# Merging three program blocks between a first attention and a layer of experts: layer norm by batch halves, four heads copied on chip, residual stored before the experts

## The chip, the cores and the metric

The kernel runs on one NeuronCore of a Trainium2 chip. The metric is the device time of one execution in microseconds (us). The engines are TensorE (PE, with its weight loads shown as PEld), VectorE (DVE), ScalarE (ACT), GpSimd (POOL) and SyncE (SP, which here only issues DMAs). Each runs its own instruction list in order; semaphores order them against each other.

## What is computed

Two layers on x of shape (2, 512, 256), all in float32. Batch b is rows 512 b to 512 b + 511; there are 1024 tokens.

```python
xn = layernorm(x)
x = x + attention0(xn)   # 16 heads of 128, causal, biases
      + ffn0(xn)         # gated mixture of 32 small experts, one mask per batch
xn = layernorm(x)
x = x + attention1(xn)   # 16 heads of 16, alibi positions, causal, biases
      + moe(xn)          # 8 experts of width 512, the best 2 for each token
```

In `moe`, a router (256 to 8) gives softmax weights; each token goes to its two best experts, `hidden = silu(gate) * up`, `y = hidden @ down`, and the outputs are summed with the two weights.

## The kernel before

**Numbers in two parts.** Where precision matters, a value is held as a high part in float32r and the rest as a low part; `mm3` (L32 to L36) makes a product of three matmuls, high by high (L34), and the two mixed ones (L35, L36). So each result that leaves PSUM and is an operand later takes one ACT instruction (high part) and one DVE instruction (low part).

**Blocks.** The program is four `nc.Block()`s; at the end of each all engines meet. Block 1 (L498) is the first layer norm, the first projections and the gated FFN. Block 2 (L780) is the first attention in 8 iterations of 2 heads by 2 batches: units u = 0 to 3, of which u // 2 is the batch. Each iteration also projects the next pair of heads; the last one (L957, `project=False`) doesn't. The output projection of batch 0 falls into unit 2 of its iteration, that of batch 1 into unit 0 of the next, and for the last pair it stands behind all iterations (L958 on PE, L1076 on DVE). At the end of block 2 POOL splits the weights of the second layer into high and low parts (L842 to L866).

**Block 3** (L1180) is the second layer norm and projections, over all 8 row tiles at once. `layer_norm` (L141): DVE takes statistics of all tiles (L155, L158), ACT a root (L176), DVE a reciprocal and the 8 normalised row tiles (L165), PE turns them (L188), ACT and DVE store high and low parts (L180, L171). Then PE makes 8 results of Q and K (each 6 matmuls of 512 columns), the router's logits (12 matmuls of 512), and 4 results of V (each 12 matmuls of 256). SP stores Q and K by m (the half of the 16 heads) to DRAM (`head_rows`, L1191) and loads heads 0 and 1 from there (`load_head`, L1151: 8 DMAs of 64 KB, and one of positions, L1162). POOL clears and sets rows (L1205 to L1215) and adds the output bias to the residual `xs` (L1218).

**Block 4** (L1399) is the second attention and the experts. 32 units (`unit`, L1396): a head and a batch; scores for the maxima (L1467), DVE maxima (L1732), the maxima turned (L1488) and copied into `q_rows` by ACT (L1650), then scores transposed (L1504), exponentials on ACT (L1658) and probabilities by V (L1520) some units behind. Units 0 and 1 are heads 0 and 1 of batch 0, units 2 and 3 those of batch 1. DVE runs the router's steps `route(u)` behind the maxima of unit u; `count` (L1471) on PE and the copy of its result (L1813, in `route(5)`) lie at unit 4 to 5: `turn_max(5)` waits for that copy. When `route(11)` and `route(13)` are done POOL scatters the tokens to `moe_rows` (L1438). ACT issues the loads of `w_gate_up` at every third unit.

Then come 23 expert tiles (gate and up L1577, hidden turned L1588, down L1597, result on DVE L1893). Into the first six tiles a list `TAIL` (L1388) puts the end of the attention, one entry behind each third of a tile; its last four entries ("sum", in tiles 4 and 5) are the attention's output projection, added to `xs` by DVE (L1870). Only then POOL stores `xs` to the output (L1443, 4 DMAs of 256 KB), waits for it, and adds the results of the tiles to the output rows by indirect accumulating DMAs (L1451), each waiting for the one before. There are 8 result buffers.

The order of the work is written out by hand, engine by engine.

## Time and profile before

| | us |
|---|---|
| median of 3 runs | 769.59 (768.72 to 771.51) |
| the profiled execution | 774.1 |
| its span, first to last instruction | 772.3 |
| PE busy | 687.2 (89%) |
| DVE busy | 415.7 (54%) |
| ACT busy | 321.7 (42%) |
| POOL busy | 229.1 (30%) |

The profile divides the span into 40 slices of 19.3 us. The row of PE is at 9 nearly everywhere but around slices 22 to 25 (425 to 483 us), where it is 7, 3, 8 and 8, and in the last slice, where it is 1. The granted TensorE clock (1.0 is 2.4 GHz, 0.5 is 1.2 GHz) falls in the same places. By time the program is: block 1 to about 78 us, the first attention to 433, block 3 to 475, the second attention to 608, the experts to the end.

### The profile page before, as it was taken

To read this page: it belongs to the slowest core of one execution; us is meant where nothing else is said; L and a number is where in the kernel's file an instruction comes from. 1 tells how busy PE (TensorE), PEld (TensorE's weight loads), DVE (VectorE), ACT (ScalarE), POOL (GpSimd) and SP (SyncE) were. 2 spreads that over 40 slices of the span, in tenths; PEclk is the share of its full clock that TensorE was granted. 3 is DMA by queue.
4 is the path that set the end of the run, shared out by engine and by line. 5 is a ranking of instruction groups with operands and counts; after the bars stand their busy time and mean duration, and the time that the engine had idled before them with its cause. 6 is when DMAs were issued, how large, how long until landed. Compare 5 with 4: busy or idle time off the path is not lost. (4 is left out here: it accounts for less than half of the span.)

```text
span 772.3 us, 12637 instructions
## 1 busy us (share of the span) xinstructions
PE 687.2 (89%) x3946; PEld 539.3 (70%) x3946; DVE 415.7 (54%) x1171; ACT 321.7 (42%) x725; POOL 229.1 (30%) x324
## 2 busy tenths in 40 slices
PE   4778899999999999999997388899799999999991
PEld 3677788888888888889887265566466567666661
DVE  6544566665666666666665754767366253322220
ACT  2303545555554555555455131456266522222210
POOL 6400516153252615325223830004400001333332
PEclk9979999999999999999999779599699999999997
DMA  9202841001010100100000025267664001233321
GB/s 301 73 0 67 260 200 42 15 22 33 0 54 0 41 14 16 38 0 14 0 0 1 7 94 194 70 176 219 184 170 134 1 15 62 55 48 49 57 40 22
DMA packets 30369, 53.80 MB, mean 70 GB/s; under 512 B 5686, under 2 KB 20438, under 8 KB 28792
## 3 DMA queue, kind: packets, MB, share of 16 engines
q1 hardware_dynamic: 24776, 38.71, 17.0%
q0 software_dynamic: 4400, 6.18, 4.6%
q10 hardware_dynamic: 1152, 8.39, 3.2%
q8 instruction: 22, 0.36, 0.2%
q14 instruction: 19, 0.16, 0.1%
HBM read 39.59 MB, written 13.67 MB: 69 GB/s over the span
## 5 line engine op out<-in xcount | busy, mean ns | idle before, releaser
L294 POOL TENSOR_SCALAR probs<-probs,recip 128x512 f32<-128x512 f32 (+3 forms) x128 | 65.8, 534 | 207.0 <-DVE recip L278 207.0
L1577 PE MATMUL bank<-w_gate_up,tile_T 128*128 x184 | 86.9, 594 | 0.0
L257 ACT ACTIVATE probs<-bank,neg_max 128x512 f32<-128x512 f32 (+3 forms) x128 | 66.5, 526 | 40.7 <-DVE neg_max L272 38.1
L272 DVE CUSTOM_DVE_ANT_0 bank<-bank,mask_row 128x512 f32<-128x512 f32 (+3 forms) x128 | 60.6, 515 | 33.4 <-PE bank L36 31.8
L1732 DVE CUSTOM_DVE_ANT_0 bank<-bank,mask_row 128x512 f32<-128x512 f32 (+3 forms) x128 | 59.0, 523 | 34.2 <-PE bank L1467 34.0
L431 DVE SCALAR_TENSOR_TENSOR qk_T_lo<-bank,biases,qk_T_hi 128x512 fp32r<-128x512 f32 x64 | 47.4, 748 | 37.3 <-ACT qk_T_hi L428 37.3
L240 PE MATMUL bank<-ident,probs 128*128 128x128 f32 x320 | 46.5, 276 | 17.2 <-DVE probs_T_lo L284 14.8
L264 ACT ACTIVATE probs_T_hi<-bank 128x512 fp32r<-128x512 f32 (+1 forms) x96 | 47.1, 530 | 32.0 <-PE bank L240 32.0
L428 ACT ACTIVATE qk_T_hi<-bank,biases 128x512 fp32r<-128x512 f32 x64 | 44.1, 690 | 36.8 <-PE bank L36 36.0
L284 DVE TENSOR_TENSOR probs_T_lo<-bank,probs_T_hi 128x512 fp32r<-128x512 f32 (+1 forms) x96 | 54.2, 592 | 6.8 <-ACT probs_T_hi L264 6.8
L1451 POOL DMA_INDIRECT out_x<-expert_out,expert_out_id x23 | 35.7, 1553 | 72.1 <-DMA out_x<-expert_out,expert_out_id 56.7
L240 PEld LDWEIGHTS bank<-ident,probs 128*128 128x128 f32 x320 | 36.7, 140 | 28.3 <-DVE probs_T_lo L284 21.9
L34 PE MATMUL bank<-xnorm_T_hi,qk_w_hi 128*128 128x512 f32 x128 | 55.4, 433 | 0.0
L35 PE MATMUL bank<-xnorm_T_lo,qk_w_hi 128*128 128x512 f32 x128 | 51.4, 402 | 0.0
L36 PE MATMUL bank<-xnorm_T_hi,qk_w_lo 128*128 128x512 f32 x128 | 51.3, 401 | 0.0
L1577 PEld LDWEIGHTS bank<-w_gate_up,tile_T 128*128 128x128 f32 x184 | 31.4, 190 | 23.2 <-issue 23.0
L1650 ACT ACTIVATE q_rows<-bank 10x512 fp32r<-10x512 f32 x32 | 18.8, 586 | 64.5 <-PE bank L1488 64.5
L1658 ACT ACTIVATE probs_T<-bank 128x512 f32<-128x512 f32 (+1 forms) x96 | 43.6, 526 | 3.1 <-PE bank L1504 2.5
L1467 PEld LDWEIGHTS bank<-k_rows,q_rows 66*128 66x128 f32 x128 | 24.1, 212 | 29.6 <-issue 21.6
L1597 PE MATMUL bank<-w_down,hidden_T 128*128 x184 | 43.6, 380 | 1.1 <-ACT hidden_T L1703 1.1
L1520 PE MATMUL bank<-probs_T,v 128*32 128x512 f32 (+3 forms) x256 | 43.7, 465 | 0.0
L1597 PEld LDWEIGHTS bank<-w_down,hidden_T 128*128 128x128 f32 x184 | 34.5, 190 | 13.1 <-issue 9.4
(275 smaller groups left out, 1719.9 us busy)
## 6 DMA issues: line engine op xcount, KB each, us to landing
w_gate_up<-in_w_gate_up ACTq DMA_DIRECT2D x8, 1024.0 KB, 5.8
qk_raw<-in_w_qk SPq DMA_DIRECT2D x16, 256.0 KB, 2.7
w_down<-in_w_down SPq DMA_DIRECT2D x4, 1024.0 KB, 14.1
q_rows<-head_rows SPq DMA_DIRECT2D x64, 64.0 KB
k_rows<-head_rows SPq DMA_DIRECT2D x64, 64.0 KB
moe_rows<-blank SPq DMA_DIRECT2D x1, 2967.0 KB, 13.0
tile_rows<-moe_rows SPq DMA_DIRECT2D x23, 129.0 KB, 2.1
v_raw<-in_w_v SPq DMA_DIRECT2D x8, 256.0 KB, 2.7
```

Of the source, the lines that this page charges most:

```text
L34: pe.matmul(out, a_hi, b_hi, start=start, stop=False, **kw)
L35: pe.matmul(out, a_hi, b_lo, start=False, stop=False, **kw)
L36: return pe.matmul(out, a_lo, b_hi, start=False, stop=stop, **kw)
L240: mm = pe.transpose(self.t_bank[n][:, at:at + P], self.probs[u % 2][:, P_AT[q] + kt * P:P_AT[q] + (kt + 1) * P], ident[:, :])
L257: act.activation(self.probs[u % 2][:, P_AT[q]:P_AT[q] + (q + 1) * P], SCORE_BANK[q], ACT.Exp, bias=self.neg_max[:, u % 2, q:q + 1], scale= ...
L272: dve.tensor_tensor_reduce(SCORE_BANK[q], SCORE_BANK[q], mask_row[:, S - (q + 1) * P:S], -1.0, FLT_MAX, ALU.add, ALU.min, self.neg_max[:, ...
L284: dve.tensor_tensor(self.pt_lo[u % self.slots][:, at:at + w], self.t_bank[n][:, 0:w], self.pt_hi[u % self.slots][:, at:at + w].bitcast(F32 ...
L294: pool.tensor_scalar(row, row, self.recip[:, u % 2, q:q + 1], 1.0, ALU.mult, ALU.mult)\
L431: return dve.scalar_tensor_tensor(qk_T[1][:, k, u, :], bank[:, :], bias_col((BQ0, BK0)[k], j, u % 2), qk_T[0][:, k, u, :].bitcast(F32), AL ...
L1577: mm = pe.matmul(GU_BANKS[k % 2][h][:, :], x_T[k % 2][:, c, :], w1_all[:, bass.ds(e, 1), c, h * INNER:(h + 1) * INNER] .rearrange("p o n - ...
L1597: mm = pe.matmul(Y_BANK[:, 0:D], hid_T[k % 2][:, ic, :], w2_all[:, bass.ds(e, 1), ic, :].rearrange("p o n -> p (o n)"), start=ic == 0, sto ...
L1732: dve.tensor_tensor_reduce(SCORE_BANK[q], SCORE_BANK[q], mask_row[:, S - (q + 1) * P:S], -1.0, FLT_MAX, ALU.add, ALU.min, neg_max[:, u % 2 ...
```

## The change

Blocks 2, 3 and 4 become one block: each engine goes on when its own semaphores allow it. Inside it

- the second layer norm and the projections go by batch halves. Statistics of batch 0 move into unit 2 of the last iteration of the first attention, its root and rows into unit 3; PE turns them before the last output projection. Batch 1 follows between the projections of batch 0;
- POOL's split of the second layer's weights moves into the last two iterations; its 32-row clearing of `q_rows` goes, and the rest waits until all rows are normalised;
- heads 0 to 3 are copied from `qk1` in SBUF to `q_rows` and `k_rows` without DRAM; the first two by batch halves. The stores to `head_rows` move from SP's to POOL's queue;
- the two V results of batch 1 and the turned logits come behind the first scores, and `route(k)` moves behind the maxima of unit k + 1 (but `route(0)`);
- the residual (with its bias) is stored at the start of the second attention; the four sums of the output projection are copied to `xs` and added to the output by accumulating DMAs, in the chain of the tiles' results;
- buffers are allocated in another order, so that the new ones don't overlap those in use.

```diff
@@ copies of heads, in place of load_head of all heads from DRAM
+            for tile, k in tiles:
+                part = n // 2 if k == 0 else n % 2
+                if head < DIRECT:
+                    source = qk1[part][rows, k, m, at].bitcast(F32)
+                else:
+                    source = scratch[k, part, head * HD1:(head + 1) * HD1, at]
+                sp.dma_start(tile[group, slot, at].bitcast(F32), source).then_inc(done, 16)
@@ sync
+            for b in range(B):
+                for k, tile in enumerate((q4, k4)):
+                    sp.wait_ge(ring1_free, low_count(b, 0, k))
+                    for head in range(2):
+                        load_head(sp, head, first_loaded[head] if b == 0 else rows_loaded[head], half(b), ((tile, k),))
+                if b == 0:
+                    sp.wait_ge(stored_alibi, 32)
+                    sp.wait_ge(k4_set, 1)
+                    for head in range(2):
+                        load_position(sp, head, first_loaded[head])
+            for head in range(2, DIRECT):
+                load_head(sp, head, rows_loaded[head])
+                load_position(sp, head, rows_loaded[head])
@@ gpsimd
+                    if u == 3 and project and not more:
+                        split1_high(pool)
+                    if not project:
+                        split1_low(pool, u)
...
+            pool.wait_ge(split1, 4 * DC)
+            pool.wait_ge(ring_full, LAST_OUT + 2)
+            pool.wait_ge(rows1_done, NT)
             pool.memset(k4[4 * HD1:96, :, :].bitcast(F32), 1.0).then_inc(k4_set, 1)
-            pool.memset(q4[4 * HD1:96, :, :].bitcast(F32), 0.0).then_inc(rows_cleared, 1)
...
+            for m in range(DC):
+                for k in range(2):
+                    pool.wait_ge(ring1_free, low_count(1, m, k))
+                    for which in range(2):
+                        pool.dma_start(scratch[k, which, m * P:(m + 1) * P, :], qk1[which][:, k, m, :].bitcast(F32))\
+                            .then_inc(stored_rows[m], 16)
+            for t in range(NT):
+                pool.tensor_tensor(xs[:, t, :], xs[:, t, :], out_bias[:, 1, :], ALU.add).then_inc(biased1, 1)
+            for n in range(4):
+                pool.dma_start(out[2 * n * P:(2 * n + 2) * P, :].rearrange("(t p) d -> p t d", p=P),
+                               xs[:, 2 * n:2 * n + 2, :]).then_inc(out_stored, 16)
...
                     if k:
-                        pool.wait_ge(y_added, 16 * k)
+                        pool.wait_ge(y_added, 16 * added_at(k))
...
+                    for n in sums_behind(k):
+                        pool.wait_ge(out_added, n + 1)
+                        pool.wait_ge(y_added, 16 * (added_at(k) + 1 + sums_behind(k).index(n)))
+                        pool.dma_start(out[2 * n * P:(2 * n + 2) * P, :].rearrange("(t p) d -> p t d", p=P),
+                                       xs[:, 2 * n:2 * n + 2, :], accum_op=ALU.add).then_inc(y_added, 16)
@@ tensor, behind the last iteration of the first attention
-            project_out(1, PAIRS - 1, RING0 + RING * (PAIRS - 1) + 4)
+            turn_rows(0)
+            project_out(1, PAIRS - 1, LAST_OUT)
...
+            pe.wait_ge(xt1_low, DC)
+            for m in range(DC):
+                for k in range(2):
+                    project_qk1(0, m, k)
+            turn_rows(1)
+            for part in range(2):
+                project_v1(0, part)
+            pe.wait_ge(xt1_low, 2 * DC)
+            for m in range(DC):
+                for k in range(2):
+                    project_qk1(1, m, k)
...
+                pe.wait_ge(ring1_free, QK_USES[1][-1] + 1)
                 scores(0)
+                first_v()
                 scores(1)
+                pe.wait_ge(ring1_free, V_USES[1][-1] + 1)
                 turn_max(0)
@@ scalar
+                    if not project and u == UNITS - 1:
+                        root(0)
@@ vector
+                    if not project and u == 2:
+                        variance(0)
+                    if not project and u == UNITS - 1:
+                        normal_rows(0)
...
+            turned_rows_low(0)
+            add_out(1, LAST_OUT)
+            for k in range(2):
+                dve.wait_ge(ring_free, LAST_OUT + k + 1)
+                for n in range(2):
+                    statistics(TS + 2 * k + n)
+            variance(1)
+            for k in range(2):
+                low_qk1(0, 0, k)
+            normal_rows(1)
...
                 for u in range(UNITS1):
                     maxima(u)
-                    route(u)
+                    if u == 0:
+                        first_v()
+                        dve.wait_ge(logits_copied, 1)
+                        route(0)
+                    elif u >= 2:
+                        route(u - 1)
...
                 def add_sum(n):
                     dve.wait_ge(sums_ready, n + 1)
-                    rows = xs[:, 2 * n:2 * n + 2, :]
-                    dve.tensor_tensor(rows, TAIL_BANK[:, :].rearrange("p (t d) -> p t d", d=D), rows, ALU.add)\
+                    dve.wait_ge(out_stored, 64)
+                    dve.tensor_copy(xs[:, 2 * n:2 * n + 2, :], TAIL_BANK[:, :].rearrange("p (t d) -> p t d", d=D))\
                        .then_inc(out_added, 1)
```

## Rows read from the trace of the kernel before

**Rows 1.** Windows: us, busy us and instructions by engine, PE clock, DMA share, GB/s.
```profile
432.70:451.90 19.20, 5.46 (x17) 3.06 (x16) 17.50 (x31) 3.89 (x6) 16.93 (x15) 0.55 0.03 7
...
474.60:488.00 13.40, 7.46 (x29) 4.93 (x29) 7.06 (x29) 3.96 (x7) 0.20 (x1) 0.67 0.59 201
488.00:504.00 16.00, 15.98 (x65) 10.73 (x66) 12.33 (x49) 5.84 (x12) 0.00 (x0) 0.53 0.21 55
541.90:546.10 4.20, 0.02 (x1) 0.02 (x1) 0.00 (x0) 0.06 (x1) 0.20 (x1) 0.74 0.54 152
546.10:556.90 10.80, 10.80 (x46) 7.47 (x48) 4.89 (x20) 3.22 (x7) 7.80 (x8) 0.50 0.67 199
```

**Rows 2.** Groups by line, 432 to 476 us: busy, mean ns, idle before.
```profile
L165 DVE TENSOR_SCALAR token_rows<-x_rows,mean_var,std 128x256 f32<-128x256 f32 x8 | 10.5, 1377 | 0.0
...
L1206 POOL MEMSET q_rows<- 32x4096 f32 x1 | 3.5, 3536 | 0.0
...
L176 ACT ACT_TABLE_LOAD x1 | 1.3, 1283 | 5.0 <-PEq L780 5.0
```

**Rows 3.** The same instruction in block 1: duration in ns, minimum, median, maximum.
```profile
L165 DVE TENSOR_SCALAR xnorm<-x_rows,mean_var,std x8: 412/712/1431, 8.6 to 13.8; 128x256 f32<-128x256 f32 x8
```

**Rows 4.** Timeline of PE, block 2's end and block 3: start, duration, idle before.
```profile
427.68 0.28 PE L36 MATMUL bank<-probs_T_hi,v_rows_lo 128*128 128x128 f32 x1
429.62 0.35 PE L34 MATMUL bank<-o_w_hi,attn_T_hi 128*128 128x256 f32 x1 [1.67 <-issue]
...
432.45 0.28 PE L36 MATMUL bank<-o_w_hi,attn_T_lo 128*128 128x256 f32 x1
...
464.53 0.40 PE L34 MATMUL bank<-xnorm_T_hi,router_hi 128*8 128x512 f32 x1
...
467.07 0.40 PE L36 MATMUL bank<-xnorm_T_hi,router_lo 128*8 128x512 f32 x1
```

**Rows 5.** Timeline of PE in the second attention.
```profile
475.97 0.87 PE L1467 MATMUL bank<-k_rows,q_rows 66*128 66x512 f32 x4 [1.32 <-PEq L1180]
...
492.16 1.38 PE L1467 MATMUL bank<-k_rows,q_rows 66*128 66x512 f32 x4
...
505.47 0.60 PE L1488 MATMUL bank<-ident,max_columns 128*10 128x128 f32 x4 [0.48 <-DVE counts L1813]
...
546.08 1.54 PE L1467 MATMUL bank<-k_rows,q_rows 66*128 66x512 f32 x4 [4.23 <-DMA k_rows<-alibi_rows]
```

**Rows 6.** Timeline of DVE, at the router's second step.
```profile
486.36 0.22 DVE L1793 TENSOR_REDUCE router_scalars<-router_work 128x8 f32<-128x64 f32 x1 [4.70 <-ACT router_work L1679]
```

**Rows 7.** The page's group of the maxima.
```profile
L1732 DVE CUSTOM_DVE_ANT_0 bank<-bank,mask_row 128x512 f32<-128x512 f32 (+3 forms) x128 | 59.0, 523 | 34.2 <-PE bank L1467 34.0
```

**Rows 8.** SP's issues of head rows: durations in ns; one issue in the timeline.
```profile
L1158 SPq DMA_DIRECT2D k_rows<-head_rows x64: 303/420/906, 465.1 to 584.8; - x64
...
532.94 0.31 SPq L1162 DMA_DIRECT2D k_rows<-alibi_rows  x1
```

**Rows 9.** Timeline of DVE in the experts: results of the 5th and last tile.
```profile
652.04 0.47 DVE L1893 TENSOR_SCALAR expert_out<-bank,tile_rows 128x256 f32<-128x256 f32 x1
...
757.11 0.47 DVE L1893 TENSOR_SCALAR expert_out<-bank,tile_rows 128x256 f32<-128x256 f32 x1
```

**Rows 10.** Timeline of POOL: last residual store, first and last accumulating DMA.
```profile
657.70 0.71 POOL L1443 DMA_DIRECT2D out_x<-x_rows  x1 [2.63 <-DVE x_rows L1870]
661.08 1.69 POOL L1451 DMA_INDIRECT out_x<-expert_out,expert_out_id  x1 [2.67 <-DMA out_x<-x_rows]
...
764.67 1.54 POOL L1451 DMA_INDIRECT out_x<-expert_out,expert_out_id  x1 [3.14 <-DMA out_x<-expert_out,expert_out_id]
```

**Rows 11.** The page's DMA issues: KB each, us from issue to landing.
```profile
head_rows<-qk_hi SPq DMA_DIRECT2D x4, 512.0 KB, 3.1
...
out_x<-x_rows POOLq DMA_DIRECT2D x4, 256.0 KB, 2.6
...
out_x<-expert_out,expert_out_id POOLq DMA_INDIRECT x23, 3.8
```

1064 lines of the change are left out of this document (568 added, 496 removed).

## The prediction

> **What bounds the kernel now.** I read the windows first, then the timeline of each engine inside the poor ones, then what each idle time waited for. Three places have room.
>
> The first is block 3. From 432.7 to 451.9 us PE has 5.46 us of work in 19.2 us, DVE is busy for 17.5, and the clock is at 0.55, so for the most part at the lower level of 1.2 GHz [rows 1]. PE waits for the layer norm. Its worst term is the eight normalised row tiles: 10.5 us at 1377 ns each, with POOL's clearing of `q_rows` (3.5 us) beside them [rows 2]. The same instruction took as little as 412 ns in block 1 [rows 3]. PE's last product of the attention starts at 427.68, its first score of the second attention at 475.97 [rows 4, 5].
>
> The second is the start of the second attention: from 474.6 to 488.0 PE is busy 7.46 of 13.4 us, then it is full for 16 us at a clock of 0.53 [rows 1]. DVE stood still for 4.70 us before the router's second step, which wants an exponential of ACT's [rows 6].
>
> The third is the end. The results of the tiles are added to the output one DMA after the other. The first one starts at 661.08, behind the last store of the residual at 657.70; the last starts at 764.67, so a link takes (764.67 - 661.08) / 22 = 4.71 us [rows 10]. The last result was on its way out of DVE at 757.11 [rows 9]. So the end waits for the chain, and the chain for its late start.
>
> In between PE is full, but for one more hole of 4.2 us at 541.9, a late load of head rows, with 10.8 us at half the clock behind it [rows 1, 5].
>
> **Part 1, up to the first score.** PE's matmuls of 512 columns start 0.231 us apart at the full clock (467.07 - 464.53 over 11), those of 256 columns 0.123 (432.45 - 429.62 over 23) [rows 4]. In the new order PE has between the last product by V and the first score: 16 transposes (at most 0.12 each, 2.0), the last output projection (24 of 256: 2.95), eight results of Q and K (48 of 512: 11.1), V of batch 0 (24 of 256: 2.95), the router (12 of 512: 2.8). Sum 21.8 us. The other half of V and the turned logits come behind the first score.
>
> What it waits for: statistics of batch 0 fall into a pause of DVE in unit 2, and cost unit 3 some 0.2 us. The root in unit 3 brings ACT's table load of 1.28 us [rows 2] in front of the last high part; I take 0.5 us of it on the path (between 0 and 1.3), as PE has three quarters of its products to make before it needs that part. So the last product by V ends at 427.96 + 0.5 = 428.5. Then DVE makes a reciprocal and four row tiles at 0.41 us before the low part of the last attention output, which is queued behind them and which the output projection wants: PE idles for 0.9 us between and beside its transposes. The rows of batch 1 need that projection added, statistics of four tiles, a root and again four rows; all that runs while PE makes the first results of Q and K, and I find PE 0.5 us early for them. The first score then comes at 428.5 + 21.8 + 1.4 = 451.7 instead of 475.97: 24.3 us earlier. The clock should stay at 1.0 up to there, since no pause of PE is longer than 1 us.
>
> Here a rule of the Trainium skill bears on one term. The trace shows the rows at 1377 ns beside the memsets and at 412 ns at best [rows 2, 3]; it doesn't show why. The skill (SBUF — State Buffer, "SBUF: two separate sides") says that DVE in a two-port mode and GpSimd take one pair of ports in turn, each for a whole instruction. By it the price falls to 0.41 us for all eight, since POOL's memsets now wait for the rows. If the slow ones had another cause, four rows would stay at 5.5 us instead of 1.65, twice on PE's path.
>
> What hides the moved parts. The split of the weights (POOL) goes into pauses of two iterations in which POOL waits for DVE's reciprocals; without that cover it would cost the length of its pieces. The clearing of 32 rows of `k_rows` (3.5 us, as rows 2 have it for `q_rows`) starts with the last normalised row at about 439.6 and ends at 443; the positions are issued at about 445. Copies of heads: an issue takes 0.42 us [rows 8], 0.46 with the pause. The first 16 start at 437, when the first low part is done, so they end with the positions at 445; with landing that is 447, 4 us before the first score. Copies within SBUF are in no row; between nothing and twice the landing of 3.1 us of a store of 512 KB [rows 11] they stay hidden. The second halves end at 452 to 453 and head 2 at 457.5; they are wanted at about 458 and 466. The eight stores to `head_rows` move from SP to POOL, 0.7 us of issue each by the residual's stores [rows 10]; nobody wants them before head 4. Behind them POOL has the bias and four stores of the residual; it is done by about 462, long before the scatter and before the weight loads of unit 3 wait for it. Removed block ends: under 1 us each, part of the 24.3.
>
> **Part 2, the start of the second attention.** V of batch 1 and the logits add 2.95 + 0.7 = 3.7 us behind the first score. Against that, the maxima of unit 2 no longer stand behind the wait of 4.70 us [rows 6]; they are made in it, and `route(2)` too comes later, so that the maxima of unit 3 follow the router's second step at once. Followed, the scores of unit 4 come 14.7 us behind the first ones instead of 492.16 - 475.97 = 16.2 [rows 5]: 1.5 us gained, between 3.7 lost and 2 gained. PE is half idle there as before, so I let the clock fall to 0.5 again for as long as before.
>
> A wait is added: `turn_max(5)` on PE waits for the copied counts, which now stand behind the maxima of unit 6. These are 4 x 0.523 = 2.1 us [rows 7], and the steps of `route(5)` some 0.6; the wait was 0.48 [rows 5]. All of PE's list is queued behind it: 2.2 us lost (0 to 3.3).
>
> Up to the experts: 24.3 + 1.5 - 2.2 = **23.6 us**, if the hole at 541.9 stays as it is. The scatter comes one unit later against the loads of heads, which can shift the hole but hardly remove the traffic.
>
> **Part 3, the end.** All in the time of the trace of before. The chain now starts with the first result and keeps up until the result of tile 4 (652.04 + 0.47 + 0.2 = 652.7 [rows 9]). From there to the start of the last link are 18 links of 4.71 = 84.8 and four new links of d: 737.5 + 4 d. The last result is ready at 757.11 + 0.47 + 0.1 = 757.7 [rows 9]. So PE and not the chain sets the end if d is up to 5.05. An accumulating direct DMA of 256 KB is in no row. Below: the plain store's link, 661.08 - 657.70 = 3.4. Above: two links of the indirect ones of 128 KB, 9.4. Between: behind its 1.54 us on POOL an indirect one needs 3.8 - 1.54 = 2.3 us; a plain store of 256 KB needs 2.6 - 0.7 = 1.9 [rows 10, 11]. With 1.9 to 4.5 behind 0.7 of issue and 0.9 between links, d is 3.5 to 6.1; I take the middle, 4.8, as both kinds have the same size in rows of 1 KB. Then the last link starts at 757.7 instead of 764.67: **7.0 us** (3.1 at 6.1, and 10.4 lost at 9.4).
>
> **The sum.** 23.6 + 7.0 = 30.6 us off a span of 772.3, so 741.7; with the 1.8 us around the span 743.5 instead of 774.1. The profiled execution lies 4.5 us above the median of 769.59, from which I count: **739.0**.
>
> **Rivals.**
> (a) *Late copies.* The head load that made the hole had its last DMA issued at 532.94, and PE started at 546.08: 13.1 us [rows 5, 8]. Here 4 MB of stores run beside the copies. With 13.1 us head 2 would be there at 470.6 and the second half of head 0 at about 465: 4 to 7 us, 743 to 746. Against it: then there was the scatter beside.
> (b) *The pause at the counts pulls the clock down.* 10.8 us at half the clock, as behind 541.9, cost 5.4: 744.5. For it: that hole was 4.2 us long, this one 2.7, and PE has just come out of a slow stretch.
> (c) *The chain stays the bound,* d of 6 to 9.4: 743 to 756.
> (d) *More than forecast.* The hole at 541.9 goes with its slow stretch: 4.2 + 5.4 = 9.6, so 729.5. Or the clock doesn't fall at the start of the attention: at most 16 - 12.3 = 3.7 us, where DVE becomes the bound [rows 1]: 735.
> (e) *The rows stay slow* (above): 3.9 + 3.4 us back, 746.
> (f) *Slower than before.* The four accumulating stores in the chain: everything is eaten when 737.5 + 4 d lies 23.6 us behind 764.67, at d = 12.7 us, and it is slower by 0.5% from 13.6. That is above the top of my bounds.
>
> **How the numbers follow.** Forecast (735 to 743) 0.42; (a) 0.12; (b) 0.10; (c) 0.12; (d) 0.16; (e) 0.04; (f) with what I overlook 0.04. The range 727 to 755 leaves out the far ends of (c) and (d), and (f). A measurement tells about 0.5% (3.8 us) from no change: faster 0.95, same 0.02, slower 0.03.
>
> **What would show it.** Part 1: normalised rows at 0.4 us, PE nearly full from 430 to 452, the first L1467 near 452 with the clock at 1.0. Part 2: an idle time of 2.5 to 3 us of PE in front of `turn_max(5)` and none of 4.7 of DVE at the router. Part 3: the first accumulating DMA right behind the first tile's result, the next in step with the tiles, direct ones near 5 us, the last one directly behind the last result. It would be wrong if d were over 6, if loads of heads made PE wait, or if the first attention's last iteration grew by more than 1 us.

## The result, and the profile after

The changed kernel takes 745.98 us in the median of 4 runs (744.97 to 748.85). The kernel before takes 770.55 beside it (768.72 to 771.53). The ratio is 0.969, with a 95% interval of 0.9654 to 0.9725: 24.6 us faster. The forecast was 739.0, the range 727 to 755. The time lies 7 us above the forecast, at the places where rivals (a) and (b) stood.

The page after: the first row is PE's busy share in 40 slices of 18.6 us, then its granted clock, then the DMA engines' share.

```profile
PE   5598899999999999999998894899899999999993
PEclk9789999999999999999999995579999999999997
DMA  9203931001010100100000057536773022433331
```

The trough of slices 22 to 25 in the kernel before (7, 3, 8 and 8) has become one deep slice, the 25th (447 to 466 us), at 4, with an 8 and a low clock behind it. It doesn't stand in the second layer norm any more. It stands in the first units of the second attention.

The timeline of PE: start, duration, and in brackets the idle time before and what ended it. These rows answer to [rows 4] and [rows 5]; the scores for the maxima, L1467 there, are L1087 here, and the turned maxima, L1488 there, are L1108.

```profile
421.21 0.35 PE L34 MATMUL bank<-o_w_hi,attn_T_hi 128*128 128x256 f32 x1 [0.30 <-issue]
...
441.77 0.80 PE L1087 MATMUL bank<-k_rows,q_rows 66*128 66x512 f32 x4
445.96 0.79 PE L1087 MATMUL bank<-k_rows,q_rows 66*128 66x512 f32 x4
457.57 1.51 PE L1087 MATMUL bank<-k_rows,q_rows 66*128 66x512 f32 x4 [10.06 <-DMA k_rows<-qk_lo]
...
481.87 1.01 PE L1108 MATMUL bank<-ident,max_columns 128*10 128x128 f32 x4 [2.88 <-DVE counts L1435]
...
526.42 0.90 PE L1087 MATMUL bank<-k_rows,q_rows 66*128 66x512 f32 x4 [2.51 <-DMA k_rows<-alibi_rows]
```

From the last output projection to the first score PE needs 20.6 us, where it needed 46.4. Then it waits 10.06 us for a copy of head 0, and at 481.87 for the counts. The late load of [rows 5] is there again at 526.42, with 2.51 us instead of 4.23.

From these rows, and from DVE's last result and the span's end, the difference can be set out by stretch. "Turn n" is the start of `turn_max(n)` on PE. The last column is what the prediction had.

| stretch, profiled executions | before | after | difference | forecast |
|---|---|---|---|---|
| start of the span to the start of the last product by V | 427.7 | 419.3 | -8.4 | +0.5 |
| from there to the first score | 48.3 | 22.5 | -25.8 | -24.8 |
| first score to turn 5 | 29.5 | 40.1 | +10.6 | +0.7 |
| turn 5 to turn 31 | 97.0 | 97.2 | +0.2 | 0 |
| turn 31 to the last result | 154.6 | 154.6 | 0 | 0 |
| last result to the end | 15.2 | 11.1 | -4.1 | -7.0 |
| sum | 772.3 | 744.8 | -27.5 | -30.6 |

The sum comes near the forecast only because a gain of 8.4 us that I hadn't forecast covers most of a loss of 10.6 of which I had forecast 0.7. The time lies in the range, but that it lies so near is in part luck. The medians differ by 3 us less than the two profiles: the profiled execution of the kernel before lay 3.6 us above its median, that of the changed one 0.7.

Windows of the first units after the change: stretch, its length, busy us of PE, its weight loads, DVE, ACT and POOL, granted clock, DMA share, GB/s.

```profile
440.00:445.00 5.00, 5.00 (x37) 3.76 (x36) 3.25 (x11) 1.40 (x3) 4.94 (x9) 1.00 1.00 356
445.00:450.00 5.00, 2.35 (x18) 1.78 (x17) 4.29 (x15) 0.58 (x1) 4.85 (x9) 0.97 1.02 383
450.00:455.00 5.00, 0.00 (x0) 0.00 (x0) 0.00 (x0) 0.00 (x0) 1.82 (x3) 0.50 0.96 324
455.00:460.00 5.00, 2.43 (x11) 2.00 (x12) 1.52 (x7) 0.03 (x1) 0.00 (x0) 0.50 0.35 85
```

From 440 to 455 the DMA engines are full, at 356, 383 and 324 GB/s; in the last 5 us of it PE, DVE and ACT stand still. The timeline of SP shows which copies are issued in that traffic (start, duration of the issue; x2 is two issues in one row):

```profile
427.52 1.22 SPq L521 DMA_DIRECT2D q_rows<-qk_hi  x2
...
437.62 0.59 SPq L521 DMA_DIRECT2D k_rows<-qk_lo  x1
...
439.03 1.39 SPq L521 DMA_DIRECT2D q_rows<-qk_hi  x2
440.47 2.50 SPq L521 DMA_DIRECT2D q_rows<-qk_lo  x2
443.00 3.24 SPq L521 DMA_DIRECT2D q_rows<-qk_hi  x2
446.28 3.34 SPq L521 DMA_DIRECT2D q_rows<-qk_lo  x2
449.67 2.25 SPq L521 DMA_DIRECT2D k_rows<-qk_hi  x1
```

A copy's issue takes 0.59 us while the engines have room, not the 0.42 of a load from DRAM [rows 8] that I had used. From 440 to 455 it takes 1.2 to 2.3 us each. GpSimd issued its eight stores to `head_rows`, 4 MB, from 438.46 to 442.98, and the residual from 448.88 on.

### The profile page after: what moved, and what is told of

Same layout as the page of the kernel before. It is cut to its first block, busy times and chain, and to the rows that moved or that the text cites. A ratio compares the mean times of both kernels' runs of the same rounds, so it can differ in the third digit from the quotient of the medians.

```text
span 744.8 us, 12676 instructions
## 1 busy us (share of the span) xinstructions
PE 674.4 (91%) x3946; PEld 530.5 (71%) x3946; DVE 406.4 (55%) x1173; ACT 320.9 (43%) x726; POOL 237.1 (32%) x335
## 4 chain that ended last, share of the span: by engine, by line
PE 67%; DVE 7%; SPq 6%; issue 4%; ACT 3%; DMA 2%; POOL 0%; DVEq 0%; ACTq 0%; POOLq 0%
PE bank L34 11%; PE bank L1197 11%; PE bank L36 10%; PE bank L35 10%; PE bank L1217 5%; SPq L521 5%; PE bank L1140 5%; PE bank L240 3%; PE bank L1087 3%; PE bank L1124 3%; ACT probs L257 2%; PE bank L1108 2%; DVE probs_T_lo L284 2%; DMA k_rows<-alibi_rows 1%; DVE bank L272 1%
## 5 line engine op out<-in xcount | busy, mean ns | idle before, releaser
L257 ACT ACTIVATE probs<-bank,neg_max 128x512 f32<-128x512 f32 (+3 forms) x128 | 66.4, 525 | 40.5 <-DVE neg_max L272 37.0
L1064 POOL DMA_INDIRECT out_x<-expert_out,expert_out_id x23 | 35.8, 1555 | 145.7 <-DVE expert_out L1520 107.0
L240 PE MATMUL bank<-ident,probs 128*128 128x128 f32 x320 | 46.4, 276 | 16.9 <-DVE probs_T_lo L284 15.1
L1197 PEld LDWEIGHTS bank<-w_gate_up,tile_T 128*128 128x128 f32 x184 | 31.4, 190 | 23.2 <-issue 23.0
L1087 PEld LDWEIGHTS bank<-k_rows,q_rows 66*128 66x128 f32 x128 | 24.2, 213 | 32.0 <-issue 24.2
L1273 ACT ACTIVATE q_rows<-bank 10x512 fp32r<-10x512 f32 x32 | 18.7, 585 | 63.6 <-PE bank L1108 63.6
L1140 PE MATMUL bank<-probs_T,v 128*32 128x512 f32 (+3 forms) x256 | 45.5, 481 | 0.0
L1087 PE MATMUL bank<-k_rows,q_rows 66*128 66x512 f32 (+3 forms) x128 | 32.3, 380 | 13.1 <-DMA k_rows<-qk_lo 10.1
## 6 DMA issues: line engine op xcount, KB each, us to landing
w_down<-in_w_down SPq DMA_DIRECT2D x4, 1024.0 KB, 14.4
```

Of the source, the lines that this page charges most:

```text
L240: mm = pe.transpose(self.t_bank[n][:, at:at + P], self.probs[u % 2][:, P_AT[q] + kt * P:P_AT[q] + (kt + 1) * P], ident[:, :])
L257: act.activation(self.probs[u % 2][:, P_AT[q]:P_AT[q] + (q + 1) * P], SCORE_BANK[q], ACT.Exp, bias=self.neg_max[:, u % 2, q:q + 1], scale= ...
L1087: mm = pe.matmul(SCORE_BANK[q], q4[0:KR, slot, b * S + q * P:b * S + (q + 1) * P], k4[0:KR, slot, b * S:b * S + (q + 1) * P], start=True, ...
L1140: mm = pe.matmul(PV_BANK[at:at + VW, kt * P:S], v1[:, b * TS + kt, head * VS:head * VS + VW], probs_T[u % SLOTS][:, PT_AT[kt]:PT_AT[kt] + ...
L1197: mm = pe.matmul(GU_BANKS[k % 2][h][:, :], x_T[k % 2][:, c, :], w1_all[:, bass.ds(e, 1), c, h * INNER:(h + 1) * INNER] .rearrange("p o n - ...
```

## Experiments

The runs differ in the first block by some us (below), so each is read by stretches. For a run's profiled execution the table gives the start of the last output projection, then the lengths from there to the first score, on to turn 5, turn 8, turn 31, DVE's last result and the end; then the span and the median of the timed runs. There were three sittings on three chips, with the kernel before in each: e1 to e4 (767.28 us for the kernel before), e0, e5, e7 and e8 (767.25), and e9 to e11 (766.50). Times of different sittings are compared by what they lie under it.

```
run                       out-pr.  score  turn5  turn8  turn31 result   end    span   median
before                     429.6   46.4   29.5    9.9   87.1   154.6   15.2   772.3   770.55
changed                    421.2   20.6   40.1   15.6   81.6   154.6   11.1   744.8   745.98
e0_changed_again           425.4   20.6   37.3   17.4   78.6   154.5   11.0   744.8   746.96
e1_stores_behind           423.1   20.6   42.7   14.5   81.4   154.6   10.9   747.7   749.81
e2_residual_behind         425.6   20.6   41.6   11.5   81.0   154.6   10.9   745.7   749.80
e3_routes_as_before        425.1   20.6   41.0   10.0   80.5   154.6   11.0   742.7   746.22
e4_split_behind_rows       424.2   46.6   29.6    9.9   82.6   154.6   15.4   763.0   766.97
e5_tail_alone              425.2   46.5   29.6   10.0   78.3   154.5   10.2   754.3   762.38
e7_stores_last             425.0   20.5   31.5   14.7   81.3   154.5   10.7   738.2   740.57
e8_last_and_routes         426.8   20.7   28.5   19.0   81.8   154.5   10.9   742.1   742.73
e9_placement_alone         425.3   48.5   26.6   10.0   83.1   154.6   15.7   763.8   765.57
e10_first_group_early      426.9   20.6   27.0    9.9   83.0   154.5   11.7   733.6   735.92
e11_early_old_routes       427.1   20.6   31.5   11.5   84.2   154.5   11.5   741.0   739.89
```

### The changed kernel once more

> The changed kernel as it is, on the chip of the runs beside it, so that these can be compared with it. The two profiles of kernels with the same first block differ by 5 us there, with the time at which the first weights land (8.1 or 10.1 us). Expected: 742 to 749; from the first score of the second attention to the end 303 us within 1.5, whatever the first block does; the last output projection to the first score 20.6.

Measured: 746.96 us (746.11 to 752.26), 0.975 of the kernel before (0.9678 to 0.9823), so 20.3 us faster by the medians, where the first measurement had 24.6. The projections took 20.6 us again, the wait for the copy 10.40. From the first score to the end it was 298.8 us, not 303: so this part varies too, by turn 5 (37.3 against 40.1) and by the hole behind turn 8 (1.06 us of wait instead of 2.51). My 1.5 us was too narrow.

### What makes the copies late

> The changed kernel with one edit: GpSimd makes the bias adds first and issues the eight stores to `head_rows` (4 MB) and the stores of the residual only when the copies of both halves of heads 0 and 1 have landed. In the changed kernel the issues of the second-half copies took 1.6 to 3.3 us instead of 0.6 to 1.2 while these stores ran, and the scores of unit 2 waited 10.06 us for a copy. Theory A (the stores' traffic holds up the copies): 16 issues of 0.63 us from 439.0 end at 449.2, the scores of unit 2 start at 449 to 451 instead of 457.6, the wait falls to 1 to 2 us, the clock doesn't fall to half before unit 4, and the kernel is 5 to 9 us faster: 737 to 741. Theory B (the copies are slow by themselves, by their number or their form): the wait stays at 8 to 10 us, the time within 1 us of 746. Theory C (the stores, now later, hold up what comes next: heads 2 and 3, head 4 or ScalarE's wait before the weight loads): unit 2 early, but a new wait of several us by unit 8, and the time 743 to 748.

```diff
+            for t in range(NT):
+                pool.tensor_tensor(xs[:, t, :], xs[:, t, :], out_bias[:, 1, :], ALU.add).then_inc(biased1, 1)
+            for head in range(2):
+                pool.wait_ge(rows_loaded[head], 16 * (HEAD_LOADS - 1))
             for m in range(DC):
...
                         pool.dma_start(scratch[k, which, m * P:(m + 1) * P, :], qk1[which][:, k, m, :].bitcast(F32))\
                             .then_inc(stored_rows[m], 16)
-            for t in range(NT):
-                pool.tensor_tensor(xs[:, t, :], xs[:, t, :], out_bias[:, 1, :], ALU.add).then_inc(biased1, 1)
```

Measured: 749.81 us (746.53 to 753.26), 17.5 us under the kernel before, so not faster than the changed kernel (20.3 and 24.6 under it). The 1.6 to 3.3 us in the expectation are rows of two issues; one issue took 1.2 to 2.3. PE's scores of units 2, 3 and 4, and SP's copies around the stores, which now start at 452.77:

```profile
450.08 0.47 PE L1087 MATMUL bank<-k_rows,q_rows 66*128 66x512 f32 x1 [0.66 <-DVE neg_max L1354]
...
453.86 1.38 PE L1087 MATMUL bank<-k_rows,q_rows 66*128 66x512 f32 x4
467.79 1.54 PE L1087 MATMUL bank<-k_rows,q_rows 66*128 66x512 f32 x4 [10.00 <-DMA k_rows<-alibi_rows]
```

```profile
453.33 0.59 SPq L521 DMA_DIRECT2D q_rows<-qk_lo  x1
453.96 1.79 SPq L521 DMA_DIRECT2D k_rows<-qk_hi  x1
455.80 1.83 SPq L521 DMA_DIRECT2D q_rows<-qk_lo  x1
```

Unit 2 starts 6.4 us behind the first score (443.69) instead of 15.8, without a wait for a copy. Unit 4, which is head 2, waits 10.00 us in its place. An issue grows from 0.59 to 1.8 us within two copies, 1.2 us after the stores began. So theory A has the mechanism and theory C the outcome: 4 MB of stores cost the copies 10 us wherever they lie among them. The Trainium skill (DMA: Bandwidth & Descriptors, "Issuing engines are not separate DMA queues") says that DMAs of all issuing engines run on the same 16 DMA engines and interleave. This run agrees: SP's issues slow down when GpSimd's stores start.

> The changed kernel with one edit: the stores to `head_rows` stay where they are, only the bias adds and the four stores of the residual (1 MB) wait until the copies of both halves of heads 0 and 1 have landed. They were issued from 448.9 on, when the copies were late already. Theory A (the 4 MB of `head_rows` hold the copies up): scores of unit 2 still at 455 to 458, the wait 7 to 10 us, the time within 1.5 us of 746. Rival (the residual's traffic, or the bias adds on GpSimd beside the maxima on VectorE, is a good part of it): scores of unit 2 at 452 or earlier and a gain of 3 us or more.

```diff
+            for head in range(2):
+                pool.wait_ge(rows_loaded[head], 16 * (HEAD_LOADS - 1))
             for t in range(NT):
                 pool.tensor_tensor(xs[:, t, :], xs[:, t, :], out_bias[:, 1, :], ALU.add).then_inc(biased1, 1)
```

Measured: 749.80 us (747.53 to 752.30). Unit 2 waits 7.68 us (13.4 us behind the first score), so the bias adds and the residual's stores together are 2.4 us of the 10.06; they come back as 3.27 us in front of unit 5, where the stores now meet the copies of head 3. The time of 746 within 1.5 us was missed by 2.3.

### The wait for the counts

> The changed kernel with the router's steps back at the unit they stood at before the change (step k behind the maxima of unit k; the changed kernel has steps 1 to 15 one unit later). Theory A: the wait of TensorE before the transposed maxima of unit 5 falls from 2.88 us to about 0.5, and the fall of the clock that comes with it (480.5 to 494, some 13 us at half) goes as well or becomes shorter; the router's second step waits for ScalarE's exponential beside the wait for the copies, which is there anyway, so that costs nothing: 2 to 6 us faster, 740 to 744. Rival B (the clock falls there whatever PE waits for, or VectorE is the one that is late): the 2.9 us come back as another wait, and the time stays within 1 us of 746. Rival C (the second step's wait of 4.7 us comes back in front of the maxima of unit 2): 1 to 3 us slower.

```diff
-                    elif u >= 2:
-                        route(u - 1)
+                    else:
+                        route(u)
```

Measured: 746.22 us (744.52 to 747.79). Two rows of PE:

```profile
469.08 1.79 PE L1087 MATMUL bank<-k_rows,q_rows 66*128 66x512 f32 x4 [3.42 <-DVE neg_max L1354]
...
486.62 0.60 PE L1108 MATMUL bank<-ident,max_columns 128*10 128x128 f32 x4 [0.48 <-DVE counts L1435]
```

```profile
480.00:485.00 5.00, 5.00 (x28) 3.02 (x26) 2.71 (x13) 1.95 (x4) 0.00 (x0) 0.58 0.37 93
485.00:490.00 5.00, 4.51 (x37) 3.19 (x36) 3.11 (x14) 1.95 (x4) 0.00 (x0) 1.00 0.95 274
```

The wait is 0.48 us again, and the clock goes back to 1.0 at 484 and stays: from turn 5 to turn 8 it takes 10.0 us, as before the change, and not 15.6 to 17.4. In the changed kernel the clock had come back too, and fell again in the pause (PE's wait there is from 479.0 to 481.87):

```profile
478.00:479.00 1.00, 0.99 (x13) 0.81 (x13) 0.48 (x1) 0.00 (x0) 0.00 (x0) 1.00 0.79 291
480.00:481.00 1.00, 0.00 (x0) 0.00 (x0) 0.90 (x7) 0.00 (x0) 0.00 (x0) 0.73 0.93 373
493.00:494.00 1.00, 1.00 (x4) 0.80 (x3) 0.00 (x0) 0.60 (x1) 0.00 (x0) 0.50 0.00 0
494.00:495.00 1.00, 1.00 (x12) 0.91 (x11) 0.92 (x3) 0.07 (x1) 0.00 (x0) 0.94 0.00 0
```

So those 2.88 us cost 5.6 to 7.4 more by the clock, which stayed at 0.5 up to 494 (in e0 for 17 us). How long it stays varies: with waits of 2.89 and 2.83 us e1 and e7 lost 4.5 and 4.7 more, about 10 us at 0.5; e2 and e11, with 2.66 and 2.74 us, lost only 1.6, some 3.4 us at 0.5. But the other end of the shift comes back as well: the maxima of unit 2 stand behind the router's second step, and unit 3 waits 3.42 us for them. Theory A and rival C both held, for 5 to 7 us and 3.4 us, and in the medians they can't be told from nothing (21.1 us under the kernel before, beside 20.3 and 24.6). The shift is good for the second step and bad for step 5.

### The first block

> The kernel before with one wait added: GpSimd splits the first weights of block 1 only when VectorE has made its eight normalised row tiles. In the profile of the kernel before the weights came at 8.05 us, GpSimd's work lay beside the rows, and these took 5.89 us; in the profile of the changed kernel, whose first block has the same code, they came at 10.18 us and the rows took 2.69 us; everything up to the second layer norm was 5 to 8 us earlier there. Theory A (the two engines take turns at a port, and the landing of a DMA decides by chance): the rows take 2.7 us, the products of the experts' gate 5 us earlier than 40.5. The time falls by up to 5 us if the executions that are timed have the slow rows, and by less, down to nothing, if only the profiled one (774.1 beside a median of 770) had them. Theory B (the placement of the tiles or the DMAs' order does it): rows take 5.9 us again. Either way the time lies between 764 and 772.

```diff
                 pool.memset(c_lo[:, :].bitcast(F32), 0.0).then_inc(consts_done, 1)
+                pool.wait_ge(rows_done, NT)
                 for h in range(2):
                     split_qk(pool, h, 0, None)
```

Measured: 766.97 us (760.42 to 768.02), 0.9986 of the kernel before (0.9954 to 1.0018). The line's durations in ns (minimum, median, maximum) and GpSimd's first operation on the weights, in the run e3_routes_as_before, then in this one:

```profile
L165 DVE TENSOR_SCALAR xnorm<-x_rows,mean_var,std x8: 431/776/1428, 8.5 to 13.8; 128x256 f32<-128x256 f32 x8
```

```profile
8.12 0.66 POOL L396 TENSOR_SCALAR qk_raw<-qk_raw 128x128 f32<-128x128 f32 x2 [4.93 <-DMA qk_raw<-in_w_qk]
```

```profile
L165 DVE TENSOR_SCALAR xnorm<-x_rows,mean_var,std x8: 409/414/419, 8.4 to 10.7; 128x256 f32<-128x256 f32 x8
```

```profile
11.18 0.66 POOL L396 TENSOR_SCALAR qk_raw<-qk_raw 128x128 f32<-128x128 f32 x2 [7.98 <-DVE xnorm L165]
```

Theory A holds in what can be seen: with GpSimd quiet all eight rows take 0.41 us, with it at work the same code takes up to 1.43. That it is a port they take turns at, no trace shows. The gate's product comes at 35.8 us instead of 40.5. Otherwise the landing of a DMA decides, and varies from execution to execution: of executions with the same first block, those whose weights came at 8.05 to 8.20 us needed 5.7 to 6.0 us for the eight rows (5 of them), those at 9.3 and 9.4 needed 4.2 and 4.3, and those at 9.9 to 10.2 needed 2.7 to 3.2 (5 of them). The changed kernel's profile had rows of 0.41 us (2.7 us for the eight), the profile of the kernel before had 5.9 us for the eight. Yet the median doesn't fall, so the timed executions of the kernel before don't lose these 5 us as a rule, or lose them elsewhere; which, these runs don't tell.

> The kernel before with nothing changed but the order in which the first attention's tiles are placed in SBUF, as the changed kernel has it. In the changed kernel and its variants the time from the first turned probabilities to the last product by V is 340.9 to 341.1 us, in the kernel before and its variants 343.5; 1.4 us of this lie ahead of the last iteration, whose code alone the change touches. Theory A (the placement gives these 1.4 us, by ports or banks of the memory): 342.0 to 342.3 in this run. Rival (the extra work that GpSimd gets in the last two iterations, or something else of the new code): 343.3 to 343.7. The whole time within 3 us of the kernel before, 764 to 771.

```diff
+    qk_raw = sbuf(st2, "qk_raw", [P, 2, DC, 2, P])
+    v_raw = sbuf(st2, "v_raw", [P, DC, 2 * P])
+    qk_w = [sbuf(st2, f"qk_w_{x}", [P, 2, DC, 2, P], F32R) for x in ("hi", "lo")]
+    v_w = [sbuf(st2, f"v_w_{x}", [P, DC, 2 * P], F32R) for x in ("hi", "lo")]
+    qk_T = [sbuf(st2, f"qk_T_{x}", [P, 2, UNITS, S], F32R) for x in ("hi", "lo")]
     att = Attention("0", st2, [banks[3], banks[4], banks[3]],
...
-    qk_raw = sbuf(st2, "qk_raw", [P, 2, DC, 2, P])
-    v_raw = sbuf(st2, "v_raw", [P, DC, 2 * P])
     o_raw = sbuf(st2, "o_raw", [P, 2, D])
-    qk_w = [sbuf(st2, f"qk_w_{x}", [P, 2, DC, 2, P], F32R) for x in ("hi", "lo")]
-    v_w = [sbuf(st2, f"v_w_{x}", [P, DC, 2 * P], F32R) for x in ("hi", "lo")]
     o_w = [sbuf(st2, f"o_w_{x}", [P, 2, D], F32R) for x in ("hi", "lo")]
-    qk_T = [sbuf(st2, f"qk_T_{x}", [P, 2, UNITS, S], F32R) for x in ("hi", "lo")]
```

Measured: one execution, 765.57 us. From the first turned probabilities (81.74) to the end of the last product by V it took 341.9 us, a little under the 342.0 to 342.3 of theory A, where the kernel before has 343.5 and the changed kernel's first profile 341.0. Up to the output projection in unit 0 of the last iteration it is 311.9 us, where the kernel before, e4 and e5 have 313.1 to 313.2 and the nine executions of the changed kernel and its variants 311.7 to 312.4. So the order of the tiles in SBUF gives some 1.2 us, as far as one execution tells. The costliest groups of instructions in the loop have the same mean durations within 2%, so what it acts on stays open.

The rest lies in the last iteration, and it isn't the change's alone. From that output projection to the next it takes 18.3 to 18.7 us in the four executions of the kernel before and its variants, and also in e0, e7 and e8, and 17.0 or 17.1 in the other six of the changed kernel. The seven that take over 18 us have a dip of the clock there, as this row of e0 shows it; the six others haven't:

```profile
405.00:415.00 10.00, 9.05 (x55) 8.63 (x56) 5.46 (x14) 3.99 (x12) 3.29 (x5) 0.83 0.01 2
```

### The end alone

> The kernel before with the third part of the change alone: the residual is stored at the start of the last block and the sums of the attention's output are added to the output by four accumulating transfers. By the prediction's own term: 7.0 us faster (the last link of the chain starts when the last result is there, not 7 us later), with links of 4.8 us while the four accumulating transfers lie between. Theory A: 6 to 8 us faster, and the last links wait for VectorE's results. Rival B (a link beside an accumulating transfer takes 5.2 us or more, as the chain of the changed kernel seems to say: 5.2, 4.8, 5.2, 5.6): 4 to 6 us faster, the last links still one behind the other. Rival C (the gain of the changed kernel lies elsewhere, its end is bound as before): under 3 us.

```diff
+                for n in range(4):
+                    pool.dma_start(out[2 * n * P:(2 * n + 2) * P, :].rearrange("(t p) d -> p t d", p=P),
+                                   xs[:, 2 * n:2 * n + 2, :]).then_inc(out_stored, 16)
                 pool.wait_ge(ids_copied, 1)
...
                         compute_op=ALU.add).then_inc(y_added, 16)
+                    for n in sums_behind(k):
...
+                        pool.dma_start(out[2 * n * P:(2 * n + 2) * P, :].rearrange("(t p) d -> p t d", p=P),
+                                       xs[:, 2 * n:2 * n + 2, :], accum_op=ALU.add).then_inc(y_added, 16)
```

Measured: 762.38 us (756.09 to 768.50), 0.9957 of the kernel before (0.9921 to 0.9994): 4.9 us by the medians, 3.3 by the ratio. GpSimd's last links, and DVE's last results:

```profile
741.84 1.55 POOL L1456 DMA_INDIRECT out_x<-expert_out,expert_out_id  x1 [4.05 <-DVE expert_out L1903]
746.23 1.55 POOL L1456 DMA_INDIRECT out_x<-expert_out,expert_out_id  x1 [2.84 <-DMA out_x<-expert_out,expert_out_id]
```

```profile
740.58 0.47 DVE L1903 TENSOR_SCALAR expert_out<-bank,tile_rows 128x256 f32<-128x256 f32 x1
...
744.12 0.47 DVE L1903 TENSOR_SCALAR expert_out<-bank,tile_rows 128x256 f32<-128x256 f32 x1
```

The links before the last wait for results, as theory A had it. The last one doesn't: the last two results lie 3.54 us apart and a link takes 4.4, so it starts 1.5 us behind its result (744.12 + 0.47 + 0.1 = 744.7). Of these, 0.7 us lie also between the result before (741.15) and its link (741.84). From the last result to the end it takes 10.2 us instead of 15.2.

### Stores behind all copies, and what is late next

> The changed kernel with the stores to `head_rows` put behind the copies of all four first heads, without the rows of these four heads (3 MB instead of 4), the bias adds ahead of them, and the weight loads one slot later (units 6 to 27 instead of 3 to 24), so that ScalarE doesn't wait for the stores. Theory A (the traffic of the stores is what makes the copies late, wherever it lies): with it behind the last copy no score waits for a copy by more than 1.5 us; scores of unit 2 about 9 us behind the first scores (15.8 in the changed kernel), scores of unit 4 15 us behind them (23.8), so 8 to 9 us are gained at unit 4, and 6 to 11 at the end with the clock: from the first score to the end 292 to 297 instead of 303. Rival (the stores now hold up head 4, wanted about 35 us behind the first scores, or the weight loads meet the scatter): a new wait of over 3 us, and less than 4 us gained at the end.

```diff
+            for head in range(2):
+                pool.wait_ge(rows_loaded[head], 16 * (HEAD_LOADS - 1))
+            for head in range(2, DIRECT):
+                pool.wait_ge(rows_loaded[head], 16 * HEAD_LOADS)
             for m in range(DC):
+                first = DIRECT * HD1 if m == 0 else 0
...
-                    if s % 3 == 0 and 3 <= s < 3 * E1 + 3:
+                    if s % 3 == 0 and 6 <= s < 3 * E1 + 6:
```

Measured: 740.57 us (739.01 to 741.49), 6.4 us under e0_changed_again on the same chip. No score waits for a copy, the scores of unit 4 come 14.2 us behind the first (23.8 in the changed kernel), and turn 5 comes 31.5 us behind the first score instead of 37.3 to 40.1. From the first score to the end it takes 292.7 us, as theory A said. The clock falls all the same, to a mean of 0.80 between 450 and 455 and to 0.5 behind it, though PE is busy for 4 of these 5 us and no idle time there is longer than 0.66: the fall doesn't need a long wait.

> The kernel of the run before this one (stores behind the copies of the four heads) with the router's steps joined: step 1 behind the maxima of unit 2, step 2 behind unit 3, steps 3 and 4 behind unit 4, and from step 5 on step k behind unit k, as in the kernel before. The copied counts then stand behind the maxima of unit 5, not of unit 6. Theory A: the wait of 2.9 us before the transposed maxima of unit 5 falls below 0.7, the clock doesn't fall there, and the kernel is 3 to 6 us faster than the run before this one. Rival (VectorE is full in these units, so that the two steps in one unit come back as a wait for its maxima): within 1 us of it.

```diff
-                    elif u >= 2:
+                    elif u in (2, 3):
                         route(u - 1)
+                    elif u == 4:
+                        route(3)
+                        route(4)
+                    elif u >= COUNT_SLOT + 1:
+                        route(u)
```

Measured: 742.73 us (741.08 to 749.93): nothing gained. The wait for the counts is 0.49 us and turn 5 comes 3.0 us earlier, but then:

```profile
487.72 1.54 PE L1087 MATMUL bank<-k_rows,q_rows 66*128 66x512 f32 x4 [5.72 <-DMA k_rows<-alibi_rows]
```

That is head 4. Its loads wait for the stores of its rows, which are issued only when head 3 has its copy. SP issues them from 476.39 to 484.31. Neither theory had this: DVE wasn't the bound, a transfer was.

> The changed kernel with three edits: the stores to `head_rows` in pieces, the quarter that heads 4 to 7 need as soon as it is made (batch 0 from about 429 on, batch 1 at about 439, 0.5 MB each), the half of heads 8 to 15 behind the copies of the first four heads, the rows of heads 0 to 3 not at all; the weight loads one slot later; the router's steps joined as in the run e8_last_and_routes. There the scores of unit 8 waited 5.7 us for head 4, whose loads stood behind 3 MB of stores. Theory A: the traffic alone decides, so with only 0.5 MB (1.4 us) in front of the second-half copies units 2 to 7 stay as there within 1.5 us, the wait for head 4 falls below 1 us, and the transposed maxima of unit 8 come 41 to 43 us behind the first scores (47.5 there, 55 in the changed kernel, 39.4 before): 4 to 6 us faster than that run, 735 to 739. Rival: the early pieces hold up the copies of heads 0 to 3 by 3 us or more, or the loads of head 4 meet the 2 MB of the second piece; then the wait only moves, and the time stays at 740 to 743.

```diff
+            for k in range(2):
+                pool.wait_ge(ring1_free, low_count(0, 0, k))
+                for which in range(2):
+                    store_rows(pool, 0, 0, k, which)
             pool.wait_ge(rows1_done, NT)
...
+            for k in range(2):
+                pool.wait_ge(ring1_free, low_count(1, 0, k))
+                for which in range(2):
+                    store_rows(pool, 1, 0, k, which)
             for t in range(NT):
```

Measured: 735.92 us (735.39 to 738.46), 0.9617 of the kernel before (0.9556 to 0.9678). It is 30.6 us under the kernel before in its sitting, where the changed kernel was 20.3 (e0) and 24.6 under it, e7 26.7 and e8 24.5. Turn 8 comes 36.9 us behind the first score, earlier than the 41 to 43 expected and 2.5 us earlier than in the kernel before (39.4), and head 4 costs nothing; of waits for loads in the first eight units 1.76 us are left, at 463.48.

```profile
475.00:480.00 5.00, 5.00 (x37) 3.17 (x36) 4.31 (x23) 3.67 (x8) 1.85 (x3) 1.00 1.03 381
```

The second piece of the stores fills the DMA engines here, and PE is full beside it at a clock of 1.0: traffic as such costs nothing where nobody waits for a transfer.

> The run before this one (stores in pieces, weight loads one slot later) with the router's steps of the changed kernel, one unit behind. It tells what the joined steps are worth when no load stands behind them. Theory A: the wait of 2.9 us before the transposed maxima of unit 5 is back, with a fall of the clock, and the kernel is 2 to 5 us slower than the run before this one. Rival: as the clock is low there anyway and loads come late, both are within 1 us.

The edit is the run before without its change to `route`. Measured: 739.89 us (736.98 to 742.84), 4.0 us slower by the medians; two of its four executions lie among those of e10, so that by the times alone this isn't clear of noise. The profiles tell more: from the first score to turn 8 it takes 43.0 us instead of 36.9. The wait for the counts is 2.74 us, turn 5 comes at 31.5 instead of 27.0 us, and the clock is 0.50 from 470 to 475 and 0.73 from 480 to 485, where the run before has 1.00. The joined steps that gave nothing in e8 give some 4 us here. And e11 lies 26.6 us under the kernel before, e7 26.7: without the joined steps the stores in pieces give nothing over the stores behind all copies.

## Why the prediction was right and wrong

**The projections** were the best of it. I had 24.8 us less from the last product by V to the first score and it was 25.8: 22.5 us instead of the 23.2 of the sum of PE's work. PE was full at a clock of 1.0 as expected, though not for the reason given: a pause under 1 us is no safeguard, as e7 shows. The rows' term held too; the timeline of DVE:

```profile
418.70 1.38 DVE L1974 TENSOR_SCALAR token_rows<-x_rows,mean_var,std 128x256 f32<-128x256 f32 x4
...
428.71 1.38 DVE L1974 TENSOR_SCALAR token_rows<-x_rows,mean_var,std 128x256 f32<-128x256 f32 x4
```

Each row takes 0.41 us, where it took 1377 ns beside GpSimd's memsets and bias adds [rows 2]. The Trainium skill (SBUF — State Buffer, "SBUF: two separate sides") named beforehand a pair of ports that DVE and GpSimd share. The run e4_split_behind_rows shows in block 1 that GpSimd's work beside them makes the rows slow; the port itself no run here shows. Rival (e) is out. No run has this part of the change alone; the 25.8 us rest on the profiles.

**The copies** were the step that failed. I wrote that the second halves "end at 452 to 453" and are wanted at about 458. They were wanted at about 448 (6.4 us behind the first score, as e1 has it) and landed at 457.5. The first score came 10 us earlier than I had it, but the first copy came earlier by as much (427.52 instead of 437), so that isn't the reason. Two terms were off. An issue takes 0.59 us, not 0.42; that used up the slack of some 5 us, but by itself it would have been just in time: in e1, with the same issues and no stores beside them, unit 2 doesn't wait for a copy. And the stores to `head_rows` were costed by their issue on GpSimd and by who wants them, as "nobody wants them before head 4"; their 4 MB in front of the copies were not costed. 4 MB at the 356 to 383 GB/s of the windows are 11 to 12 us, and the wait is 10. Of the wait some 6 to 9 us reach turn 5 (37.3 and 40.1 us against 31.5 in e7), the rest is made up behind it (from unit 2 to turn 5 it takes 24.3 and 21.1 us against 25.1). I had this as rival (a), with 4 to 7 us and a chance of 0.12, and argued against it that the scatter was beside the loads then. One of my own signs of being wrong, that loads of heads make PE wait, has come. The stores' own bytes against the engines' rate would have given the 10 us beforehand.

**The counts.** The wait of 2.88 us was forecast as 2.7. Rival (b) put the clock's share at 5.4 us; from turn 5 to turn 8 it is 5.7 more here and 7.5 in e0 beside 9.9. So (b) was right in mechanism, and near in size in this profile: the clock was at 1.0 and fell in the pause. It should have stood in the forecast, with a wide price, since other executions lost 1.6 to 4.7 us to the same pause.

**Units 0 to 4** were followed to 14.7 us. Where no copy is late (e7, e11) it is 14.2 and 14.4, so that working was right and is hidden here by the copies.

**Turn 5 to turn 31** shows no difference in the sum, but of two parts: the 5.7 us of the counts, and a hole smaller by as much (2.51 us of wait with the clock soon back, instead of 4.23 and 10.8 us at half clock). That hole isn't the change's. From turn 8 to turn 31 the kernels with the old order have 87.1, 82.6, 78.3 and 83.1 us, those with the new one 78.6 to 84.2. The profile that I read had the worst of it.

**The end.** 7.0 us were forecast; from the last result to the end it is 4.1 less, and the medians of e5 give 4.9 (3.3 by the ratio). Two terms were too low, and a third wasn't there. The chain after the change, on GpSimd:

```profile
634.12 1.26 POOL L1071 DMA_DIRECT2D out_x<-x_rows  x1 [2.69 <-DVE x_rows L1497]
639.33 1.20 POOL L1071 DMA_DIRECT2D out_x<-x_rows  x1 [3.94 <-DMA out_x<-x_rows]
644.15 1.19 POOL L1071 DMA_DIRECT2D out_x<-x_rows  x1 [3.61 <-DMA out_x<-x_rows]
649.38 1.66 POOL L1064 DMA_INDIRECT out_x<-expert_out,expert_out_id  x1 [4.05 <-DVE expert_out L1520]
653.84 1.24 POOL L1071 DMA_DIRECT2D out_x<-x_rows  x1 [2.79 <-DMA out_x<-expert_out,expert_out_id]
659.42 1.65 POOL L1064 DMA_INDIRECT out_x<-expert_out,expert_out_id  x1 [4.34 <-DMA out_x<-x_rows]
```

The direct links take 5.21, 4.82 and 5.58 us, 5.2 in the mean (the third, 5.23, may have been ended by a result of DVE); I had 4.8, and 5.05 as the point from which the chain decides. The chain still caught up, since most indirect links behind them take 4.5 to 4.7 us, a little under the 4.71 of before. What was missed is the last step: I let the last link start with its result, but the result before it had come only 3.5 us earlier, less than a link. So it starts 1.8 us late in any case. Behind its start the end takes 8.75 us (736.05 to 744.8), where it took 7.63; these 1.1 us had no term, and what they are stays open. In the bracket behind my 7.0 us the gain at d = 6.1 should have been 2.8, not 3.1. Rivals (c) and (f) are out.

**Ahead of the change** 8.4 us came that I hadn't forecast. 5.9 us are there before the attention's first turned probabilities (84.44 and 78.55), for the most part the rows of block 1, which ran beside GpSimd in one profiled execution and not in the other (e4, the code before with all rows at 0.41 us, is there at 79.03). Some 1.3 us are the placement, an edit in the diff that I had given no term, and 1.7 the dip of the clock in the last iteration, which the changed kernel hasn't in this profile and has in e0. Against that, the last units take 0.5 us more in all nine executions of the changed kernel and its variants: that fits the 0.5 of my sum. I had read rows of 412 and 1431 ns as a property of block 1 and not as the mark of a race between a DMA and an engine.

**The sum** counted 30.6 us from the median of 769.59. That a part of the profiled execution's 4.5 us above the median lay in the very places that vary (block 1, the hole) was no harm to the sum, as I left both as they were. The measured gain of 24.6 us is 6 less than forecast: 6 to 9 us lost to the copies, 5.6 to the clock behind the counts and 3 at the end, against what came ahead of the change and at the hole.

## What to carry to other kernels

A transfer that is moved off the path still has its bytes: divide them by the rate of the DMA engines, and lay that time in front of every transfer that is issued behind it and soon wanted. Cut it by who needs which part when. Here the stores behind all copies were worth 6.4 us (e7, with the weight loads one slot later); the quarter that is wanted soon early, and the rest last, gave another 4 only together with the joined steps (e10, counted under the kernel before). An edit that gains nothing by itself (the joined steps in e8, the pieces in e11) can be worth some 4 us once the wait behind it is gone, so ask of each null result what was late next. And before a trace is taken for the kernel, ask which of its waits depend on when a DMA lands: they make up 5 us in the first block and up to 9 us behind turn 8 here, in code that is the same there.

## What the runs showed of the hardware

A copy of 16 partitions from SBUF to SBUF takes SP 0.59 us to issue, a load of the same shape from DRAM 0.42. When the DMA engines are full, the issue itself becomes longer, 1.2 to 2.3 us, within two copies of the start of the other traffic; so SP's own timeline shows congestion that no wait shows. An accumulating direct DMA of 256 KB makes a link of 4.7 to 5.6 us (e5 and the changed kernel), an accumulating indirect one of 128 KB mostly 4.4 to 4.9. The clock fell to 0.5 in the start of the attention in every run, in a wait of 10 us or with PE busy for 4 of 5 us. And a pause of 2.7 to 2.9 us took it from 1.0 to 0.5 in all six executions that had one there; it stayed there for 3.3 to 17 us.
